# One head's least exponential in place of 128 reciprocals, in the gate of the experts

### What does this kernel compute?

```python
gates = jax.nn.sigmoid((x @ w_gate).reshape(b, n, HEADS, EXPERTS).transpose(0, 2, 1, 3))
sel = jnp.argmax(gates, axis=-1)
gm = jax.nn.one_hot(sel, EXPERTS, dtype=x.dtype) * gates
values = jnp.einsum('bhne,ehdk,bnd->bhnk', gm, value_experts, x)
...
out = jnp.einsum('bhij,bhjk->bhik', attn, values)
out = jnp.einsum('bhne,ehkd,bhnk->bhnd', gm, output_experts, out)
```

### What does the change do?

Since 1/(1+e) falls as e rises, the largest gate of a head belongs to its least exponential. The kernel after takes the least of the 8 exponentials of a head first, adds one to these 16 values a partition, compares 1+e with that in one operation, and takes the reciprocal of the 16 values alone. `gx`, `geq`, and the three operations behind them stay. The seven counts of the semaphore stay too; the reciprocal carries the fourth, and the operation after it waits for the third and then for the fifth in place of the fourth and the fifth.

```diff
         eg = sb("eg", [C, HB, NE])
-        g = sb("g", [C, HB, NE])
+        least = sb("least", [C, HB])
         gx = sb("gx", [C, HB])
...
                 dve.wait_ge(q["b_eg"], b + 1)
-                V.tensor_scalar(eg[:], eg[:], 1.0, None, ALU.add).then_inc(n, 1)
+                V.tensor_reduce(least[:], eg[:], AX.X, ALU.min).then_inc(n, 1)
                 wait(dve, n, k + 1)
-                V.reciprocal(g[:], eg[:]).then_inc(n, 1)
+                V.tensor_scalar(least[:], least[:], 1.0, None, ALU.add).then_inc(n, 1)
                 wait(dve, n, k + 2)
-                V.tensor_reduce(gx[:], g[:], AX.X, ALU.max).then_inc(n, 1)
+                V.scalar_tensor_tensor(geq[:], eg[:], 1.0, least[:].unsqueeze(3).to_broadcast([P, C, HB, NE]),
+                                       ALU.add, ALU.is_equal).then_inc(n, 1)
+                V.reciprocal(gx[:], least[:]).then_inc(n, 1)
                 wait(dve, n, k + 3)
-                V.tensor_tensor(geq[:], g[:], gx[:].unsqueeze(3).to_broadcast([P, C, HB, NE]), ALU.is_equal
-                                ).then_inc(n, 1)
-                wait(dve, n, k + 4)
                 V.tensor_tensor(geq[:], geq[:], w8_s[:].unsqueeze(1).unsqueeze(1).to_broadcast([P, C, HB, NE]),
                                 ALU.mult).then_inc(n, 1)
                 wait(dve, n, k + 5)
```

### What does the profiler show before the change?

How to read it: one execution, slowest core, us unless ns; L and a number is a source line. 1 busy time by engine, 2 the same in 40 slices (tenths; PEclk the granted TensorE clock), 3 DMA queues, 4 the chain that set the end, 5 groups by cost and what they waited for, 6 DMA issues and landing times. The chain is left out here.

```text
span 1497.5 us, 32591 instructions
## 1 busy us (share of the span) xinstructions
PE 1440.1 (96%) x10940; PEld 1269.0 (85%) x10940; DVE 1218.1 (81%) x2359; ACT 821.0 (55%) x1850; POOL 751.1 (50%) x1833
## 2 busy tenths in 40 slices
PE   8889999999999999999999999987999999998998
PEld 6658888888888888888888887867999999998997
DVE  5778889889898898898898887768888888857664
ACT  4354454555454455455554544315777767677775
POOL 1433346355354454453463452226777777457772
PEclk8789999999999999999999999998999999999999
DMA  5100000000000000000000003006777777887872
GB/s 193 60 8 8 1 15 2 15 16 1 15 5 12 15 5 12 15 1 15 16 1 15 9 1 127 1 1 166 188 187 192 196 192 192 263 335 296 310 304 75
DMA packets 135426, 130.43 MB, mean 87 GB/s; under 512 B 7232, under 2 KB 125248, under 8 KB 128768
## 3 DMA queue, kind: packets, MB, share of 16 engines
q1 hardware_dynamic: 135296, 128.79, 27.8%
HBM read 72.93 MB, written 55.84 MB: 86 GB/s over the span
## 5 line engine op out<-in xcount | busy, mean ns | idle before, releaser
L737 PE MATMUL ps_l<-ve_f,oe 128*128 128x128 f32 x2048 | 275.7, 279 | 0.8 <-DVE ve_f L1741 0.8
L737 PEld LDWEIGHTS ps_l<-ve_f,oe 128*128 128x128 f32 x2048 | 248.8, 192 | 23.1 <-issue 20.5
L1741 DVE SCALAR_TENSOR_TENSOR ve_f<-ps_s,oT 128x512 f32<-128x512 f32 x248 | 166.4, 679 | 4.1 <-PE ps_l L737 2.3
L2935 POOL TENSOR_TENSOR d_s<-d_ex 128x1024 f32<-128x1024 f32 x31 | 125.3, 4041 | 83.2 <-ACT d_ex L2685 83.2
L1702 DVE COPY_PREDICATED vals<-oh,ps_l 128x1024 f32<-128x1024 int32 x112 | 146.8, 1311 | 17.2 <-PE ps_l L477 15.1
L2560 PE MATMUL ps_s<-d_ex,arena 128*128 128x128 f32 x1024 | 121.5, 278 | 7.0 <-DVE d_ex L2828 7.0
L2560 PEld LDWEIGHTS ps_s<-d_ex,arena 128*128 128x128 f32 x1024 | 118.7, 194 | 7.4 <-DVE d_ex L2828 7.4
L475 PE MATMUL ps_l<-veH,x1H 128*128 128x512 f32 x256 | 115.4, 451 | 0.8 <-DVE vals L1702 0.7
L1293 ACT ACTIVATE ve_f<-ps_l,r 128x128 f32<-128x128 f32 x128 | 47.3, 369 | 125.7 <-DVE r L1714 125.4
L2548 PE MATMUL ps_l<-arena 128*128 (+1 forms) x960 | 112.2, 275 | 2.3 <-ACT d_raw L2680 2.3
L2548 PEld LDWEIGHTS ps_l<-arena 128*128 128x128 f32 x960 | 109.6, 192 | 2.5 <-ACT d_raw L2680 2.5
(11 more groups left out here) (332 smaller groups left out, 3865.8 us busy)
## 6 DMA issues: line engine op xcount, KB each, us to landing
logits<-d_raw SPq DMA_DIRECT2D x128, 256.0 KB, 3.5
e_lt<-logits SPq DMA_DIRECT2D x32, 1024.0 KB, 5.2
y_slots<-d_ys SPq DMA_DIRECT2D x64, 256.0 KB, 4.6
d_ex<-y_slots SPq DMA_DIRECT2D x8, 1024.0 KB, 6.9
e_y<-y_slots SPq DMA_DIRECT2D x6, 1024.0 KB, 6.8
d_w<-W SPq DMA_DIRECT2D x16, 256.0 KB, 3.4
arena<-xT SPq DMA_DIRECT2D x16, 128.0 KB, 2.4
arena<-x SPq DMA_DIRECT2D x16, 128.0 KB, 2.5
```

Source lines behind the costliest of these rows:

```text
L737: last = pe.matmul(ps_u[:, cols], oe[:, hp, e, :], mo[:, n % MO, hp, :], start=False, stop=(e == NE - 1 and hp == HP - 1), skip_group_chec ...
L1741: V.scalar_tensor_tensor(mo[:, n % MO, :, :].rearrange("p a n -> p (a n)"), chosen_of(b, c), float(NE - e), oT[:, u, c, :, :].rearrange("p ...
L2935: G.tensor_tensor(s8[:], part[:, 0:8, :], part[:, 8:16, :], ALU.add).then_inc(n, 1)
```

### How long did it take before?

| what | value |
| --- | --- |
| time, median of 3 runs | 1499.13 us (1498.7 to 1500.88) |
| span of the profiled execution | 1497.5 us |
| busy, whole span: PE, DVE, ACT, POOL | 1440.1, 1218.1, 821.0, 751.1 us |
| busy in 130 to 910 us (the steady slots, 780 us): PE, DVE, ACT, POOL | 776.15, 680.35, 400.18, 368.63 us |
| granted TensorE clock in 130 to 910 us | 1.00 |
| executions of the gate | 16, first at 65.9 us, last at 911.7 us |

### What was expected?

TensorE was taken to set the pace, busy 776 of 780 us; removing its 0.10 to 0.16 us wait at line 544 in 13 slots saves 1.3 to 2.1 us, giving 1497.4 us, range 1494.4 to 1500.2 us.

### What happened to the run time?

The kernel needs nearly the same time, 0.19% less.

The kernel with the new gate takes 1496.14 us (median, 1493.54 to 1499.55) against 1499.14 us for the kernel before (1495.96 to 1500.88). The ratio is 0.9981 with a 95% interval of 0.9972 to 0.9990: a small gain clear of the noise, between 1.5 and 4.2 us. Single executions of one kernel differ by up to 8 us over all runs (1494.96 to 1502.74 us for the kernel before), so what follows is read from the steady slots of one trace of each kernel. Their lengths differ by at most 0.06 us within six of the eight traces, and by 0.2 us within the other two.

The account below looks back on a forecast made before the run.

Parts of the forecast that it names:

- within 0.2%: Whole kernel: time changes by no more than 0.2% against before; chance 0.76.
- faster: Whole kernel: faster than before by over 0.2%; chance 0.19.
- the pace is TensorE's, and VectorE's time counts only where TensorE waits for it: Steady slots: TensorE busy 776 of 780 us, VectorE 680; a shorter gate pays only where TensorE waits right behind it.
- the gate becomes 0.8 us shorter: VectorE's gate: about 0.8 us less in each of 16 gates, 12.8 us of VectorE time.
- TensorE loses 0.10 to 0.16 us a slot at line 544: Line 544: TensorE loses 0.10 us from the matmul ahead, perhaps 0.06 more behind; the shorter gate removes this.
- would have given 4.9 us: Weight load of line 544: waits 0.38 us in 13 slots; if all were TensorE's, the kernel takes 1494.2 us.
- all this gives 1.3 to 2.1 us: Line 544 over 13 slots: 0.10 to 0.16 us each, 1.3 to 2.1 us saved in all.
- most of the saved time becomes waiting at the predicated copies: VectorE: most of the 12.8 us saved becomes waiting, as the predicated copies wait for values from TensorE.
- the other waits stay: TensorE's later wait for line 1776 stays, since VectorE falls back into step at the copies before it.
- The forecast's strongest way to the other side: Shifted VectorE and ScalarE order makes a new 0.2 us wait a slot, about 1502.3 us; chance of slower 0.05.

Follow-up runs that it names:

- further filling: Unused VectorE operations at the head of the new gate: reciprocal and addition over 128, 1496.70 us; two reciprocals of 128, 1507.35 us.

### Why was the prediction right, and where its sizes were off?

The forecast was 1497.4 us in a range of 1494.4 to 1500.2 us, most likely within 0.2% of before; measured were 1496.14 against 1499.14 us, a ratio of 0.9981 (0.9972 to 0.9990). The direction and the mechanism held. The gain was larger than the 1.7 us forecast, at the edge between "within 0.2%" and "faster", and the saved time of VectorE did not go where the forecast put it.

*The main cause.* The gain is a short wait of TensorE that went away. VectorE runs the gate first in each slot and the scaling by dt behind it; TensorE's transposes of line 544 overwrite what the scaling reads. In the kernel before the scaling ended 4.94 us behind the start of the gate's exponentials, just too late, and TensorE took 0.336 us from the matmul ahead to line 544 and 0.165 us onwards; in the kernel after it ends at 4.27 us, and they are 0.232 and 0.108 us, together 0.161 us less a slot. The steady slot, from the start of one gate's exponentials to the next, fell from 57.72 to 57.53 us. That it is the time of the scaling and not the shorter gate is shown by the old gate left whole, with its last three operations moved behind the scaling: the scaling ended at 4.27 us too, the slot 57.58 us and the kernel 1496.11 us (ratio 0.9982, 0.9972 to 0.9993). In the other direction, one more reciprocal of 128 numbers in the old gate moved the scaling to 5.75 us, and the kernel took 1510.06 us. In each of the four kernels whose scaling ended at 4.84 us or later, line 544 started 0.055 to 0.057 us behind its end, in every steady slot.

*That the pace is TensorE's, and VectorE's time counts only where TensorE waits for it.* Right, in the two places that were tried. One more reciprocal of 128 numbers (0.95 us) in every slot behind the scaling cost nothing (1496.20 us, the slot at 57.53 us as in the kernel after). Put into the new gate, ahead of the scaling, the same operation cost nothing either, with the scaling at 4.71 us. With further filling there that moved the scaling to 4.84 us the slot was 57.59 us, at 5.52 us 58.27 us. Between these two the slot grows by 0.67 us for 0.69 us: nothing up to an edge between 4.71 and 4.84 us, and nearly the full price beyond it.

*That the gate becomes 0.8 us shorter.* Too small, without effect. From its first operation to the statistics behind it, it went from 2.75 to 1.72 us, 1.03 us less. The addition over 128 was counted at 0.267 us, a mean with one execution of 0.87 us in it; in a steady slot it takes 0.23. The reciprocal of 16 numbers takes 0.244 us, as estimated (0.25), but it stands behind an operation that it need not wait for, and took only 0.16 us of VectorE's sequence (564.60 to 564.76). Only about 0.2 us of the saving was of use: with the scaling 0.23 us earlier the slot was as short as with 0.67 us.

*That TensorE loses 0.10 to 0.16 us a slot at line 544.* Right: 0.104 us into line 544 and 0.057 us behind it. This was read from how far apart the matmuls start, 0.33 us where the pace was 0.23. The wait of the weight load, 0.38 us a slot, would have given 4.9 us, and TensorE does not lose that: in the kernel after the load of line 544 starts at 568.17 us, 0.23 us ahead of its matmul and beside the one before it (568.16), so the wait took the place of overlap that cost nothing. With one reciprocal of 128 put into the new gate, ahead of the scaling, the load still waited (it started 0.053 us behind the scaling's end), and the slot of 57.53 us lost nothing by it. The Trainium skill, "TensorE: Matmul & The Clock Gate", section "Step-by-step: what each phase is for", says that TensorE pulls weight loads ahead of running matmuls where the row groups do not conflict or the load goes into the background buffer; the trace agrees that a load runs ahead, by the 0.23 us of the kernel after.

*That all this gives 1.3 to 2.1 us.* This is the term that was mis-sized. The 13 steady slots were counted at up to 0.16 us; the traces show 0.185 us in a steady slot and 2.41 us in the 13. Some 0.036 us a slot, which were not foreseen, are in the matmuls that run in the 2 us ahead of line 544: those of 512 columns start 0.234 us apart in all three kernels with the old gate and 0.229 in all five with the new one, whatever the scaling did, and ten steps add up to 1.760 and 1.724 us. With the 0.161 us at line 544 that makes 0.20 us, of which 0.185 are left at the end of the slot. The cause of the 0.036 us stays open. Four of the five kernels with the new gate have a tile of 128 numbers again, and three of them reciprocals of 128 in the gate, so it is neither the smaller tile by itself nor the shorter gate; that later tiles lie elsewhere in memory, or that the operations of the gate differ, was not tried alone.

*That most of the saved time becomes waiting at the predicated copies.* It became waiting, but not there. Between 130 and 910 us the wait of the copies for TensorE went from 12.5 to 12.1 us. VectorE's waits grew ahead of them, for TensorE's transposes of line 537, which the scaling reads (none to 3.2 us) and for the decays of the Mamba block (`ep`, 5.6 to 11.4 us).

*That the other waits stay.* Right: the weight loads of TensorE still wait 4.0 us for a later operation of VectorE, that of line 1776, now 1775. The forecast's strongest way to the other side, a new wait of 0.2 us a slot from a shifted order, did not come.

*A warning on the span.* The two profiled executions differ by 3.7 us. Of that 2.28 us lie ahead of the first gate, where nothing was changed, and the rest of the program behind the slots took 2.24 us longer; both vary so between executions of all kernels here.

### What carries over to other kernels?

When one engine is busy throughout, look for the one place where it waits for the engine whose work you shorten, and take the cost from the distance between the starts of its own instructions (0.34 us where the pace is 0.23), not from the wait of a weight load (0.38 us), which may only replace overlap. Such a place has an edge: some 0.2 us of the 1.03 us saved brought the whole gain here, and moving three operations behind the one that TensorE waits for brought most of it without making anything cheaper. To judge a gain of 0.2%, compare the means of the steady slots of two traces, look at how even the slots are (within 0.06 us in six of eight traces here, 0.2 us in two), and cut off the start and the end, which vary by several us.

### What did the runs show of the hardware that was not expected?

In these traces operations of VectorE that have nothing left to wait for start before the one ahead has ended: a reciprocal of 128 numbers shown with 0.95 us moved the next operation by 0.87 us, one of 16 numbers shown with 0.24 us by 0.16, and an addition over 128 shown with 0.16 us by 0.07. Between operations that wait for each other's count the start of the next comes later than the end (0.29 us shown, 0.33 from start to start, in the first reduction of the new gate; 0.95 shown, 0.99 from start to start, in the reciprocal of 128 of the old one). Durations in the rows are thus neither what an operation adds without a wait nor what it adds with one. The reciprocal is shown with 167 ns for 4 numbers a partition, 244 for 16, 353 for 32 and 953 for 128: by an estimate from these, some 6.3 ns for each number and 0.14 us besides.
